# Expert results scattered to token order, and expert weights in two buffers

### Which function is being tuned?

```python
probs = jax.nn.softmax(x @ gate_w + gate_b, axis=-1)
idx = jnp.argmax(probs, axis=-1)
prb = jnp.take_along_axis(probs, idx[:, None], axis=1)[:, 0]
one_hot = jax.nn.one_hot(idx, E, dtype=jnp.float32)
pos = (jnp.cumsum(one_hot, axis=0) * one_hot).sum(-1).astype(jnp.int32) - 1
kept = pos < C
buf = jnp.zeros((E, C, D)).at[idx, jnp.where(kept, pos, C)].set(x, mode='drop')
hmid = jax.nn.relu(jnp.einsum('ecd,edf->ecf', buf, w1) + b1[:, None, :])
ybuf = jnp.einsum('ecf,efd->ecd', hmid, w2) + b2[:, None, :]
y = ybuf[idx, jnp.minimum(pos, C - 1)] * (prb * kept)[:, None]
y = jnp.nan_to_num(y, nan=0.0, posinf=10000.0, neginf=-10000.0)
```

### Which lines change?

Slot rows become 264 floats wide: 256 channels, the token's number plus one, and seven zeros. The experts turn the number into a row of `results`, which is now in token order; a slot that holds no token sends its row to a spare place. GpSimd scatters the result rows, four indirect DMAs a tile. The combination loads plain rows on SyncE's queue, and its stores are issued by ScalarE. The token stage fills `results` with zeros (24 transfers) and the slots in 30 transfers instead of 18, and no longer computes `from_slot`. Of the experts' weights the split halves are held twice; W1 and W2 share one buffer for the unsplit weights, are loaded in the first and the second tile of the expert ahead, and are split in the second and the third. The loops over experts and over stored chunks are unrolled.

```diff
+ROW = CH + 8
 # token_stage
-        FILLS = 18
-        FILLS_EACH = 2
+        FILLS = 30
+        FILLS_EACH = 3
...
+                sp.dma_start(results[1 + n * W:1 + (n + 1) * W].rearrange("(p r) n -> p (r n)", p=P),
+                             zeros[:, 0:SUB * CH]).then_inc(results_zeroed, 16)
...
+                last = nc.vector.tensor_copy(xn2[:, n % RING, :, CH:CH + 1].rearrange("p j a -> p (j a)"), ids[:, tiles(n)])
                 last.then_inc(xn2_done, 1)
...
-                st.then(ts(column(tmp), column(pos), float(capacity - 1), None, ALU.min))
-                st.then(tt(column(tmp), column(tmp), column(off), ALU.add))
-                st.then(nc.vector.tensor_copy(from_slot[:, ts_of], column(tmp)))
 # experts
-        w1_in_sb = sb("ew1_in", [P, KT, F])
-        w2_in_sb = sb("ew2_in", [P, FT, CH])
-        w1_sb = sb("ew1", [P, 2, KT, F], F32R)
-        w2_sb = sb("ew2", [P, 2, FT, CH], F32R)
+        whole = sb("ewhole", [P, KT * F])
+        w1_in_sb = whole[:].rearrange("p (k f) -> p k f", k=KT)
+        w2_in_sb = whole[:].rearrange("p (f c) -> p f c", f=FT)
+        w1_sb = sb("ew1", [P, 2, 2, KT, F], F32R)
+        w2_sb = sb("ew2", [P, 2, 2, FT, CH], F32R)
...
-            with engine.Fori(0, E // 2 - 1) as it:
-                two_experts(it, False)
-            two_experts(E // 2 - 1, True)
+            for it in range(E // 2):
+                two_experts(it, it == E // 2 - 1)
...
+            def load_w2(expert):
+                sp.wait_ge(w1_split, expert + 1)
+                sp.dma_start(w2_in_sb, w2[bass.ds(expert, 1)].rearrange("a (f p) c -> p (a f) c", p=P)).then_inc(w2_in, 16)
+
             def two_experts(it, last):
                 for j, n, expert, e, i in tiles(it):
                     if not (last and j == 2 * RT - 1):
                         load_rows(n + 1, 1 - i)
+                    if j % RT == 0 and not (last and e == 1):
+                        sp.wait_ge(w2_split, expert + 1)
+                        load_w1(expert + 1, 1 - e)
                     sp.wait_ge(y_done, 3 + (n + 1) * S)
-                    sp.dma_start(rows_out[bass.ds(n, 1)].rearrange("a r s c -> r (a s) c"), y[:, i]).then_inc(stored[i], 16)
-                    if j % RT == 0 and not (last and e == 1):
-                        sp.wait_ge(w1_split, expert + 1)
-                        sp.wait_ge(w2_split, expert + 1)
-                        load_weights(expert + 1, 1 - e)
+                    if j % RT == 1 and not (last and e == 1):
+                        load_w2(expert + 1)
...
+        @block.gpsimd
+        def _(pool):
+            def two_experts(it, last):
+                for j, n, expert, e, i in tiles(it):
+                    pool.wait_ge(ids_done, n + 1)
+                    for s in range(S):
+                        pool.wait_ge(y_done, 3 + n * S + s + 1)
+                        pool.indirect_dma_start(results[:], bass.IndirectOffsetOnAxis(ap=ids[:, i, s:s + 1], axis=0), y[:, i, s], None
+                                                ).then_inc(stored[i], 16)
...
                     if not final:
                         split_xt(n + 1)
-                        if j % RT == RT - 1:
-                            split_w1(expert + 1)
+                    if not (last and e == 1):
+                        if j % RT == 1:
+                            dve.wait_ge(hid_mm, expert * RT * FT)
+                            split_w1(expert + 1, 1 - e)
+                        if j % RT == 2:
+                            dve.wait_ge(y_mm, 1 + expert * RT * S)
+                            split_w2(expert + 1, 1 - e)
...
+                    nc.vector.scalar_tensor_tensor(out=empty[:], in0=x[:, i, :, CH], scalar=0.0, in1=spare[:, n * S:(n + 1) * S],
+                                                   op0=ALU.is_equal, op1=ALU.mult).then_inc(empty_done, 1)
+                    dve.wait_ge(empty_done, n + 1)
+                    nc.vector.tensor_tensor(ids[:, i], empty[:], x[:, i, :, CH], ALU.add).then_inc(ids_done, 1)
                     st = Steps(dve, nought_step, n * S * 2)
                     for s in range(S):
                         dve.wait_ge(y_mm, 1 + n * S + s + 1)
                         nc.vector.tensor_tensor(y[:, i, s], ps_y[s % 2][0:R, 0:CH], b2_sb[0:R, e], ALU.add).then_inc(y_done, 1)
-                        if s == S - 1 and not final and j % RT == RT - 1:
-                            split_w2(expert + 1)
 # combine
-            for n in range(CHUNKS):
-                if n >= SLOTS:
-                    pool.wait_ge(rows_used, n - SLOTS + 1)
-                for j in range(SUB):
-                    at = n * SUB + j
-                    pool.indirect_dma_start(rows[:, n % SLOTS, j], None, results[:],
-                                            bass.IndirectOffsetOnAxis(ap=from_slot[:, at:at + 1], axis=0)
-                                            ).then_inc(rows_in[n % SLOTS], 16)
+            for n in range(CHUNKS):
+                slot = n % SLOTS
+                sp.wait_ge(rows_used, 1 + n)
+                sp.dma_start(rows[:, slot], tokens[n:n + 1].rearrange("a (j p) c -> p (a j) c", p=P)).then_inc(rows_in[slot], 16)
...
+                    act.dma_start(out[b:b + 1, :, c * W:(c + 1) * W].rearrange("a (k p) n -> p (a k) n", p=P), img[:, i]
+                                  ).then_inc(stored[i], 16)
```

More of the change, by code:

```diff
@@ L869, in token_stage @@
 def token_stage(nc, spent, attn, x, w_proj, bp_cols, eye, w_key, temperature, bias, near_masks, gate_w, gate_b_row, capacity, rank, base,
-                trash_place, prefix, near_only, t2, slots, to_slot, from_slot, weight):
+                trash_place, prefix, token_ids, near_only, t2, slots, results, to_slot, weight):
     with ExitStack() as ctx:
@@ L915, in token_stage @@
         mhalf = sb("fmhalf", [P, SUB])
-        zeros = sb("fzeros", [P, EXPERTS * capacity // P * CH // FILLS])
+        zeros = sb("fzeros", [P, EXPERTS * capacity // P * ROW // FILLS])
         tch = sb("ftch", [P, 2, KT, W])
@@ L940, in token_stage @@
         rstd2 = sb("frstd2", [P, SUB])
-        xn2 = sb("fxn2", [P, RING, SUB, CH])
+        xn2 = sb("fxn2", [P, RING, SUB, ROW])
+        ids = sb("fids", [P, TT])
         xt2 = sb("fxt2", [P, 2, KT, W])
@@ L971, in token_stage @@
         zeroed = sem("f_zeroed")
+        results_zeroed = sem("f_results_zeroed")
         masks_done = sem("f_masks_done")
@@ L1054, in _ @@
                 load_chunk(n)
-            for dst, src in ((rk[:], rank[:, :, 0:RT]), (bs[:], base[:, :, 0:RT]), (trash[:], trash_place[:]), (tri[:], prefix[:])):
+            for dst, src in ((rk[:], rank[:, :, 0:RT]), (bs[:], base[:, :, 0:RT]), (trash[:], trash_place[:]), (tri[:], prefix[:]),
+                             (ids[:], token_ids[:])):
                 sp.dma_start(dst, src).then_inc(route_in, 16)
@@ L1058, in _ @@
             fills = 0
-            sp.wait_ge(pool_set, 8)
+            sp.wait_ge(pool_set, 9)
             for n in range(CHUNKS):
@@ L1078, in _ @@
             sp.wait_ge(zeroed, FILLS * 16)
+            sp.wait_ge(results_zeroed, CHUNKS * 16)
         @block.gpsimd
@@ L1082, in _ @@
             nc.gpsimd.memset(zeros[:], 0.0).then_inc(pool_set, 1)
+            nc.gpsimd.memset(xn2[:, :, :, CH:ROW], 0.0).then_inc(pool_set, 1)
             nc.gpsimd.memset(mhalf[:], -0.5).then_inc(pool_set, 1)
@@ L1091, in _ @@
                 pool.sem_clear(counter)
-            pool.wait_ge(pool_set, 2)
+            pool.wait_ge(pool_set, 3)
             def scale_of(n):
@@ L1215, in normalise2 @@
                 for j in range(SUB):
-                    last = ts(xn2[:, n % RING, j], t2[:, n * SUB + j], mv2[:, j, 0:1], rstd2[:, j:j + 1], ALU.subtract, ALU.mult)
+                    ts(xn2[:, n % RING, j, 0:CH], t2[:, n * SUB + j], mv2[:, j, 0:1], rstd2[:, j:j + 1], ALU.subtract, ALU.mult)
+                if n == 0:
+                    dve.wait_ge(route_in, 5 * 16)
+                last = nc.vector.tensor_copy(xn2[:, n % RING, :, CH:CH + 1].rearrange("p j a -> p (j a)"), ids[:, tiles(n)])
                 last.then_inc(xn2_done, 1)
@@ L1255, in choose @@
                 st.then(tt(table(hot), table(rprob), to_experts(top), ALU.is_equal))
-                dve.wait_ge(route_in, 4 * 16)
+                dve.wait_ge(route_in, 5 * 16)
                 st.then(tt(table(count), table(hot), rk[:, :, 0:count_of], ALU.mult))
@@ L1303, in _ @@
             dve.wait_ge(masks_done, 1)
-            dve.wait_ge(pool_set, 8)
+            dve.wait_ge(pool_set, 9)
             for s in range(STEPS):
@@ L1335, in _ @@
             act.wait_ge(consts_in, 11 * 16)
-            act.wait_ge(pool_set, 8)
+            act.wait_ge(pool_set, 9)
             def prob_out(n):
@@ L1425, in _ @@
             pe.wait_ge(consts_in, 11 * 16)
-            pe.wait_ge(pool_set, 8)
+            pe.wait_ge(pool_set, 9)
             def prob_transposes(n):
@@ L1537, in count_tokens @@
                 pe.wait_ge(hot_done, r + 1)
```

(108 more changed lines are left out.)

24 lines of the change are left out of this document (9 added, 15 removed).

### Where does the old version spend its time?

One profiled execution on the slowest core, in us unless ns is written; L12 is line 12 of the kernel. 1 busy time (PEld: TensorE's weight loads), 2 busy tenths in 40 slices (PEclk: granted clock), 3 DMA queues, 4 the chain that ended last, 5 costly groups with the idle time before them and its releaser, 6 DMA issues. The chain is left out here.

```text
span 3116.3 us, 53439 instructions
## 1 busy us (share of the span) xinstructions
PE 2774.0 (89%) x17655; PEld 1723.6 (55%) x17655; DVE 2318.2 (74%) x3202; ACT 1669.0 (54%) x2323; POOL 483.8 (16%) x317
## 2 busy tenths in 40 slices
PE   5885799999999999999999996899992989899973
PEld 5775544444444444444444443676662888888862
DVE  5664589998899988999999995567663666666653
ACT  2442577877778777787777873344430222222212
POOL 1321211110111101111111111013332000000026
PEclk9997899999999999999999998999985999999985
DMA  5667442331423314233142112543312222222226
GB/s 172 219 229 217 143 95 58 70 83 40 94 60 70 83 40 92 61 70 83 40 101 52 40 37 84 182 121 107 97 46 74 67 68 67 68 67 68 67 76 194
DMA packets 179094, 288.54 MB, mean 93 GB/s; under 512 B 19512, under 2 KB 157312, under 8 KB 173696
## 3 DMA queue, kind: packets, MB, share of 16 engines
q1 hardware_dynamic: 171904, 266.15, 31.5%
q0 software_dynamic: 6912, 18.88, 1.9%
HBM read 166.63 MB, written 108.92 MB: 88 GB/s over the span
## 5 line engine op out<-in xcount | busy, mean ns | idle before, releaser
L731 ACT ACTIVATE aprobs<-ass 128x960 f32<-128x960 f32 (+5 forms) x1440 | 1223.3, 957 | 343.3 <-PE ass L773 343.2
L662 DVE TENSOR_TENSOR asums<-asums,aprobs 128x1920 f32<-128x1920 f32 (+1 forms) x400 | 831.5, 2149 | 0.0
L2340 ACT ACTIVATE erelu<-eph,eb 128x480 f32<-128x480 f32 x192 | 127.1, 662 | 524.7 <-PE eph L2425 495.3
L787 PE MATMUL aso<-aprobs,v_first 128*32 128x480 f32 (+1 forms) x2880 | 329.6, 560 | 0.0
L787 PE MATMUL aso<-aprobs,av 128*32 128x480 f32 (+1 forms) x2880 | 328.1, 558 | 0.0
L607 POOL TENSOR_TENSOR ao<-ao,arden 128x480 f32<-128x480 f32 (+1 forms) x40 | 100.9, 2523 | 1345.0 <-DVE arden L698 1345.0
L2438 PE MATMUL epy<-ew,ehid 128*120 128x256 f32 x2304 | 286.9, 287 | 11.9 <-DVE ey L2384 11.9
L2438 PEld LDWEIGHTS epy<-ew,ehid 128*120 128x120 f32 x2304 | 281.5, 188 | 13.5 <-DVE ey L2384 13.4
L2425 PE MATMUL eph<-ext,ew 128*128 128x480 f32 x1152 | 258.4, 384 | 10.3 <-DVE ew L2354 6.2
L773 PE MATMUL ass<-q_first,k_first 128*128 128x480 f32 (+1 forms) x864 | 228.8, 396 | 19.7 <-issue 16.1
L2425 PEld LDWEIGHTS eph<-ext,ew 128*128 128x128 f32 x1152 | 218.4, 191 | 43.6 <-issue 11.0
(11 more groups left out here) (198 smaller groups left out, 3260.8 us busy)
## 6 DMA issues: line engine op xcount, KB each, us to landing
ew_in<-w SPq DMA_DIRECT2D x16, 1024.0 KB, 9.5
slots<-fzeros SPq DMA_DIRECT2D x18, 640.0 KB, 6.7
ex<-slots SPq DMA_DIRECT2D x24, 480.0 KB, 6.0
results<-ey SPq DMA_DIRECT2D x24, 480.0 KB, 4.0
cx<-x SPq DMA_DIRECT2D x4, 2304.0 KB, 9.1
v_tok<-cvt SPq DMA_DIRECT2D x24, 384.0 KB, 2.5
qh<-chi SPq DMA_DIRECT2D x24, 384.0 KB, 2.5
kh<-chi SPq DMA_DIRECT2D x24, 384.0 KB, 3.1
```

The source lines that it names most:

```text
L662: nc.vector.tensor_tensor(sums[:, acc, :, 0:w], first, probs[:, slot:slot + HG, 0:w], ALU.add).then_inc(add_done, 1)
L731: nc.scalar.activation(probs[:, slot:slot + end - t, 0:w], ps_s[:, t % BANKS:t % BANKS + end - t, 0:w], ACT.Exp, scale=SCALE).then_inc(exp ...
L787: last = nc.tensor.matmul(ps_o[h * HD:(h + 1) * HD, 0:w], v_sb[g][:, kt, h * HD:(h + 1) * HD], probs[:, kt % RING * HG + h, 0:w], start=(k ...
L2340: nc.scalar.activation(relu[:, f % 2], ps_h[f % 4][:, 0:RW], ACT.Relu, bias=b1_sb[:, e, f:f + 1]).then_inc(relu_done, 1)
```

### How fast was the old version?

| Measure | Value |
|---|---|
| Profiled execution, its own time | 3118.37 us |
| Span of the profile | 3116.3 us |
| TensorE matmul busy | 2774.0 us (89%) |
| VectorE busy | 2318.2 us (74%) |
| ScalarE busy | 1669.0 us (54%) |
| GpSimd busy | 483.8 us (16%) |
| Mean traffic of the DMA engines | 93 GB/s |
| Results of the first expert tile's first quarter added | at 2416.7 us |
| Last result stored by the experts | at 3010.04 us |
| First gather of the combination | at 3014.81 us |

### What was predicted before the run?

TensorE was taken to bound the experts, GpSimd's gathers the combination, afterwards DMA and two output buffers. 3118 - 23 (experts) - 18 (combination) + 3 (token stage) = 3080 us, set to 3077 for the stalls' clock cost; range 3045 to 3105.

### Did it help?

The edit saved 1.5% of the run time.

The changed kernel takes 3072.31 us (median of four runs, 3059.45 to 3078.97) against 3115.73 us (median of four) before; the ratio is 0.9853, 95% interval 0.9821 to 0.9885. It is faster by 1.5%.

A forecast was written before the change was run, and what follows sets the result against it.

The forecast's parts named there:

- 23 us: Experts: net gain forecast, from 30 us for row stalls and 5 us for the clock, less 12 us for output waits.
- another 3 us for the clock: Experts: the stalls' clock cost taken to be a little larger, which moved the forecast from 3080 to 3077 us.
- 18 us: Combination: gain forecast as 24 x 0.75 us, once 72 x 1.25 us of gather issue on GpSimd goes.
- Pace of a chunk: Combination: from about 3.85 us to an estimated 3.1 us with two output buffers; 2.4 us at best by the DMA engines.
- Tail and start: even: Kernel's start and end: no time gained or lost there.
- The stalls for rows at the seven expert changes: Experts: TensorE's 31.9 us of stalls, with 2 MB of weights queued ahead of the rows, would yield 30 us.
- The waits for the output additions: Experts: the wait for the output PSUM, 11.9 us in seven cases, doubles with splits in two tiles; 12 us lost.
- 5 us more for the clock: Experts: 5 us gained for the clock after the stalls and the three loop jumps, on top of 30 us.
- The 9.4 MB of zeros: Token stage: 9.4 MB more of zeros, for the most part off TensorE's path; 3 us lost.

### Why was the prediction right?

The forecast of 3077 us was met by 3072.3 us, but that it came so close is luck: two misses outweighed each other. In the profiles the experts gained 15.0 us, where 23 us and another 3 us for the clock were forecast; the combination gained 25.7 us with its later start counted, where 18 us were forecast.

The main cause of the gain is the combination: plain rows on SyncE's queue instead of three indirect gathers on GpSimd for each chunk of 384 tokens. First fetch to end fell from 101.5 to 68.7 us; with the gathers put back, in token order and with the stores left on ScalarE, it took 100.3 us and the kernel 3100.3 us. So the issue of the gathers, 1.25 us each, had set the pace, not the order of the rows and not the queue of the stores. The Trainium skill ("DMA: Bandwidth & Descriptors", section "Issuing engines are not separate DMA queues") says that transfers started by different engines run on the same DMA engines and only issue time is saved. The unchanged 100.3 us with the stores issued by another engine agrees, but is no test of it, since the gathers set the pace there.

- Pace of a chunk, forecast to fall from 3.85 to 3.1 us with two output buffers as the limit: right in its limit, too slow in size. It measured 2.53 us on average. With four output buffers it was 2.03 us and the stage took 57.0 us, so two buffers were the limit and not the DMA engines, which were full only then, at 380 GB/s. That is also less than the 2.4 us that the forecast took for the best the DMA engines could do. The forecast of 18 us gained was 32.8 us in this stage.
- "Tail and start: even": wrong. From the last addition of the experts to the first fetch of the combination now pass 11.85 instead of 4.79 us, 7.1 us given back. Net of that the combination gave 25.7 us.
- The stalls for rows at the seven expert changes, 30 us to be gained: right, 31.9 us went to nothing. Their cause was the order in one queue: the old kernel with nothing changed but the rows issued ahead of the weights lost these waits and took 3065.4 us, no slower than the whole change. The second weight buffer was not needed: the changed kernel with one buffer, and both weights again ahead of the rows, waited 12.9 us for rows and took 3060.2 us against 3072.3 us.
- The waits for the output additions, forecast to double because the splits of the next expert's weights stand ahead of the additions in two tiles of an expert instead of one, 12 us lost: 17.3 us (11.9 to 29.2 us), since each of the fourteen is 2.1 us and not 1.7 us.
- "5 us more for the clock" to be gained once the stalls are gone: this step was wrong. In the experts TensorE was busy for 561.6 us before and 563.7 us after with the same products. At a full clock they take 543 us, as the two kernels show that have no such waits or shorter and fewer: 542.6 us with the rows first, 543.2 us with the splits behind the additions. So the slower products had cost some 19 us before, most of it behind the seven stalls of up to 4.8 us (the next 96 products took 12.1 to 13.5 us instead of 11.5 us), and some 20 us after, behind waits of 2.1 us. Of these 20 us the lower clock is some 17 us: behind eleven of the fourteen waits 48 products took 7.5 and not 5.9 us. The change removed one cause and put another in its place. The experts gained 15.0 us where 23 us were forecast.
- That these waits and their clock are one cause is shown by moving the splits of the weights behind the additions, with the rows ahead of W2: TensorE's idle time in the experts fell from 31.3 to 2.8 us, its busy time from 563.7 to 543.2 us, and the kernel took 3025.8 us.
- The 9.4 MB of zeros, 3 us lost: the first expert product starts 1.6 us later, but among the eight profiles it starts between 2388.8 and 2404.4 us, so the cost is too small to be seen here.

The Trainium skill ("TensorE: Matmul & The Clock Gate", section "HAM oscillation — how this bites in real kernels") describes loops in which waits throw TensorE back to half its clock over and over. This case agrees: 48 products took 7.46 us behind a wait of 2.07 us and 5.82 us ahead of it.

### What carries over to other kernels?

When TensorE sets the pace, price a wait by its length and by the slower products behind it, and compare its busy time with that of the same products at a full clock: here 20 us of slower products stood beside 31 us of idle time. Ahead of buying buffers, look at the order within one queue and within one engine: here two reorderings, rows ahead of weights in the old kernel (3065.4 us) and splits behind additions in the changed one (3025.8 us), each moved the kernel by 1.5% with no stage redesigned. A new way to move results is judged to its first use, since part of its gain may return as a later start of the next stage.

### What did the runs show of the hardware?

- Waits as short as 2.1 us lowered TensorE's clock at times and at times did not. Three profiles of the same expert code, with fourteen such waits (in two of them one was shorter), had eleven, nine and three that were followed by slow products, and busy times of 563.7, 560.8 and 550.5 us; what decides it is not shown. Seven waits of 1.7 us in another kernel left TensorE at 542.6 us and a mean clock of 1.00.
- Behind a block that ends with scatters on GpSimd, the next block's first fetch came 11.85 us after the last addition, against 4.79 us behind plain stores. The last scatter had landed within 2.7 us of its issue, and for 8 us nothing ran and nothing was moved. A single gather early in the block did not lengthen the gap (5.1 us from start to start, 5.2 us without it).
- Plain loads and stores of 384 KB reached 333 GB/s over the stage, and 380 GB/s in its middle, on this core once four output buffers kept them in flight, against 187 GB/s over the stage with gathers.
- Rows of 1056 instead of 1024 bytes did no harm that can be seen: the median time from issue to landing of a tile's rows was 4.9 us, and 6.0 us before.
